# Keeping the even batches' transposed keys in device memory for the second attention

**Profiler page.** The page is one execution under the profiler, slowest core; times in us unless marked ns, Lnnn a source line. Parts: engine busy times, 40 slices in busy tenths (PEclk is TensorE's granted clock), DMA queues, the critical chain, the costliest instruction groups (busy, mean ns, idle before and its releaser), DMA issues.

```text
span 1227.4 us, 34103 instructions
## 1 busy us (share of the span) xinstructions
PE 1162.0 (95%) x13540; PEld 924.6 (75%) x13540; DVE 805.8 (66%) x2198; ACT 801.8 (65%) x1443; POOL 635.0 (52%) x630
## 2 busy tenths in 40 slices
PE   5379999999999999999999999989899999999998
PEld 4269999999999999999999988734688888344443
DVE  2157777777777777777777775352676772687776
ACT  3157777777777777777777765231566562899997
POOL 1178878888888888888888874082011100000000
PEclk8579999999999999999999999676999997899999
DMA  6663444344444434444444420940088740000000
GB/s 157 176 187 97 103 113 115 95 115 102 115 107 108 121 93 112 101 116 113 98 120 97 112 54 3 262 93 0 7 174 174 153 101 1 1 1 9 8 1 16
DMA packets 150407, 114.49 MB, mean 93 GB/s; under 512 B 30548, under 2 KB 131336, under 8 KB 150248
## 3 DMA queue, kind: packets, MB, share of 16 engines
q1 hardware_dynamic: 149864, 111.30, 37.7%
q10 hardware_dynamic: 384, 1.00, 0.3%
HBM read 62.75 MB, written 3.07 MB: 54 GB/s over the span
## 4 chain that ended last, share of the span: by engine, by line
PE 91%; DVE 2%; DMA 2%; ACT 1%; POOL 1%; SPq 1%; issue 1%; DVEq 0%
PE ps_t L1437 24%; PE ps_o L1452 13%; PE ps_s L1427 12%; PE ps_s L879 5%; PE ps_o L851 4%; PE ps_t L653 4%; PE ps_m L1402 3%; PE ps_o L889 3%; PE ps_m L889 3%; PE ps_s L814 3%; PE ps_t L837 2%; PE ps_m L1468 2%; PE ps_t L879 1%; PE ps_s L372 1%; PE ps_o L1461 1%; PE ps_t L900 1%
## 5 line engine op out<-in xcount | busy, mean ns | idle before, releaser
L1315 DVE CUSTOM_DVE_ANT_0 sc<-ps_s,bias_sb 128x500 f32<-128x500 f32 x672 | 442.0, 675 | 197.6 <-PE ps_s L1427 193.5
L1239 ACT ACTIVATE ptT<-ps_t 125x512 f32<-125x512 f32 x672 | 382.4, 614 | 188.2 <-PE ps_t L1437 180.0
L1437 PEld LDWEIGHTS ps_t<-id_sb,sc 128*125 128x125 f32 x2688 | 401.3, 188 | 22.9 <-issue 0.2
L1437 PE MATMUL ps_t<-id_sb,sc 128*125 128x128 f32 x2688 | 405.1, 273 | 0.0
L1153 POOL TENSOR_SCALAR sc<-sc,negmax 128x1500 f32<-128x1500 f32 x224 | 340.2, 1519 | 110.8 <-DVE negmax L1323 110.6
L1427 PE MATMUL ps_s<-kst,qbd 120*128 120x500 f16 (+2 forms) x672 | 257.4, 384 | 23.3 <-POOL qbd L1138 23.2
L1452 PE MATMUL ps_o<-ptT,vp 125*32 125x112 f32 x6144 | 173.7, 261 | 0.0
L1452 PEld LDWEIGHTS ps_o<-ptT,vp 125*32 125x32 f32 x6144 | 143.0, 110 | 15.4 <-issue 0.2
L1138 POOL TENSOR_TENSOR qbd<-qs,window_sb 120x280 f16<-120x280 f16 (+2 forms) x160 | 85.5, 560 | 41.0 <-DMA qs<-q_rows 41.0
L989 DVE TENSOR_TENSOR kst<-kst 128x448 f16<-128x448 f32 x128 | 77.9, 622 | 41.2 <-ACT kst L967 40.8
L1427 PEld LDWEIGHTS ps_s<-kst,qbd 120*128 120x128 f16 (+2 forms) x672 | 67.4, 100 | 43.2 <-POOL qbd L1138 23.7
(11 more groups left out here) (214 smaller groups left out, 1600.3 us busy)
## 6 DMA issues: line engine op xcount, KB each, us to landing
kv<-in_ctx_dram SPq DMA_DIRECT2D x24, 672.0 KB
kst<-kT SPq DMA_DIRECT2D x96, 118.1 KB
kst<-hl SPq DMA_DIRECT2D x96, 118.1 KB
kvx<-in_ctx_dram SPq DMA_DIRECT2D x12, 672.0 KB
kst<-in_ctx_dram SPq DMA_DIRECT2D x12, 672.0 KB
kst<-kT SPq DMA_DIRECT2D x96, 70.9 KB
kst<-hl SPq DMA_DIRECT2D x96, 70.9 KB
normed<-in_ctx_dram SPq DMA_DIRECT2D x8, 672.0 KB
```

The lines of the kernel that those rows point to most:

```text
L1239: act.activation(turned(t, q), ps_t[0:KP, q, :].rearrange("p (c r) -> p c r", r=P), ACT.Exp).then_inc(probs, 1)
L1315: dve.tensor_tensor_reduce(out=sc[:, s, KT * j:KT * (j + 1)], in0=ps_s[:, j, 0:KT], in1=bias_sb[:, t, KT * j:KT * (j + 1)], scale=SCALE0, ...
L1437: last = pe.transpose(ps_t[0:KP, q, P * c:P * (c + 1)], sc[:, slot(n), KP * cc:KP * (cc + 1)], id_sb[:, :])
```

**Starting point.**

- median of three runs: 1225.06 us
- the profiled execution's own time: 1229.2 us
- span in the profile: 1227.4 us
- TensorE matmuls busy: 1162.0 us (95%)
- VectorE busy: 805.8 us (66%)
- ScalarE busy: 801.8 us (65%)
- GpSimd busy: 635.0 us (52%)
- mean granted clock of TensorE: 0.938
- read from and written to device memory: 62.75 MB, 3.07 MB

**Task.**

```python
x = x + tanh(g_xattn[0]) * L0_xattn(layernorm(x), ctx, ctx, bias, w_out)   # 16 heads, bias, projection
x = x + tanh(g_ffn[0])   * L0_ffn(layernorm(x), router, W1, b1, W2, b2)    # 8 experts of 64, gelu, top 2
x = x + tanh(g_xattn[1]) * L1_xattn(layernorm(x), ctx, ctx, scale)         # one head of 128
x = x + tanh(g_ffn[1])   * L1_ffn(layernorm(x), W_router, W1, b1, W2, b2)  # 8 experts of 512, relu, top 2
# L1_xattn: softmax(q @ k.T * scale) @ k, x is (32, 56, 128), ctx is (32, 1500, 128), all float32
```

**Modification.** The first attention stores `keys_T` of each even batch, both float16 halves, in a new tensor of device memory. The second attention loads those back for the even batch of a pair, two pairs ahead, and turns and splits the odd batch's keys alone. The remaining turn now stands before the last third of the value products, and the earlier one is gone from between the probabilities' turn and the first third. The score products read the loaded keys with a step that skips the padding column of each block of 126.

```diff
+        k_kept = nc.dram_tensor("k_kept", (B // 2, P, 2, KC * KE), F16)
...
+        KR = KC * KE + S2
+        k2_loaded = [ptT[:, KR * r:KR * r + KC * KE].bitcast(F16)... for r in range(2)]
+        k2_turned = [ptT[:, KR * r + KC * KE:KR * (r + 1)].bitcast(F16)... for r in range(2)]
...  in stack_keys(b, u), first attention, SyncE
+                if u == 0:
+                    sp.dma_start(k_kept[b // 2, :, :, :], keys_T[u][:, :, :]).then_inc(kept, 16)
...  in keys_out(b, j), first attention, ScalarE
+                    if b % 2 == 0:
+                        act.wait_ge(kept, 16 * (b // 2))
...  in second_attention_sync
+            def load_turned(p):
+                sp.dma_start(k2_loaded[p % 2], k_kept[p, :, :, :]).then_inc(k2_in[p % 2], 16)
...
             sp.wait_ge(attended, B)
+            sp.wait_ge(kept, 16 * NP2)
...
             for p in range(1, RING):
                 load(p, p)
-            for p in range(1, NP2 - RING + 1):
-                sp.wait_ge(pv2, p)
-                load(p + RING - 1, (p - 1) % RING)
+            sp.wait_ge(y_part, PAIRS)
+            load_turned(0)
+            sp.wait_ge(y_part, 3 * PAIRS)
+            load_turned(1)
+            for p in range(NP2 - 2):
+                if 0 < p <= NP2 - RING:
+                    sp.wait_ge(pv2, p)
+                    load(p + RING - 1, (p - 1) % RING)
+                sp.wait_ge(scored2, p + 1)
+                load_turned(p + 2)
...  in scores(p, r), TensorE
                 for j in range(TH):
-                    pe.wait_ge(k2_low, TH * (2 * p + 1) + j + 1)
+                    if j == 0:
+                        pe.wait_ge(k2_in[r], 16 * (p // 2 + 1))
+                    pe.wait_ge(k2_low, TH * p + j + 1)
                     for i, (qh, kh) in enumerate(PRODUCTS):
-                        for u in range(2):
-                            last = pe.matmul(ps_s[HALF * u:HALF * (u + 1), j, 0:KT], q2[:, r, qh, u, :],
-                                             k2T[:, r, u, kh, KT * j:KT * (j + 1)], start=i == 0, stop=i == 2)
+                        loaded = k2_loaded[r][:, kh, KTE * j:KTE * (j + 1)].rearrange("p (c k) -> p c k", k=KE)[:, :, 0:KP]
+                        for u, keys_of in enumerate((loaded, k2_turned[r][:, kh, KT * j:KT * (j + 1)])):
+                            last = pe.matmul(ps_s[HALF * u:HALF * (u + 1), j, 0:KT], q2[:, r, qh, u, :], keys_of,
+                                             start=i == 0, stop=i == 2)
...  in pair(p, w, k, left), TensorE
-                if left > 1:
-                    turn_keys(pe, w2, k2, 0, lambda j: after_probs(pe, j, p))
-
                 for c in range(KC):
                     if c == 2 * CT and left > 1:
-                        turn_keys(pe, w2, k2, 1, lambda j: after_keys(pe, j, keys_before(p) + 1))
+                        turn_keys(pe, w2, k2, lambda j: after_probs(pe, j, p))
+                    if c == 0:
+                        pe.wait_ge(ctx2_in[w][0], LOADED * (k + 1))
```

More of the change, by code:

```diff
@@ L137, in flamingo @@
         WH = E * F1 // 2
-        LATE = 4 * S2 + KC * P
+        LATE = 2 * (KC * KE + S2) + KC * P
         w1_parts = [ptT[:, LATE:LATE + WH], bias_flat[:, 2 * E * F1:2 * E * F1 + WH]]
@@ L154, in flamingo @@
         x_out = ptT[0:RT, 0:TR * D].rearrange("p (i d) -> p i d", d=D)
-        k2T = ptT[:, 0:4 * S2].bitcast(F16).rearrange("p (r u h n) -> p r u h n", r=2, u=2, h=2)
-        p2T = ptT[:, 4 * S2:4 * S2 + KC * P].rearrange("p (c n) -> p c n", n=P)
+        KR = KC * KE + S2
+        k2_loaded = [ptT[:, KR * r:KR * r + KC * KE].bitcast(F16).rearrange("p (h n) -> p h n", h=2) for r in range(2)]
+        k2_turned = [ptT[:, KR * r + KC * KE:KR * (r + 1)].bitcast(F16).rearrange("p (h n) -> p h n", h=2) for r in range(2)]
+        p2T = ptT[:, 2 * KR:2 * KR + KC * P].rearrange("p (c n) -> p c n", n=P)
         kst_f = kst[:, :, :].rearrange("p a n -> p (a n)").bitcast(F32)
@@ L273, in flamingo @@
         q2_high = sem("q2_high")
+        kept = sem("kept")
+        k2_in = [sem(f"k2_in{r}") for r in range(2)]
         k2_high = sem("k2_high")
@@ L574, in mixture0_tensor @@
                     spread_scale(pe, 2, (k - 11) // 4)
-            turn_keys(pe, 0, 0, 0, lambda j: None, range(0, 2))
+            turn_keys(pe, 0, 0, lambda j: None, range(0, 2))
             centre(pe, 2, 3)
@@ L579, in mixture0_tensor @@
             pe.wait_ge(ln_done, NQ * 2 + 3)
-            turn_keys(pe, 0, 0, 0, lambda j: None, range(2, TH))
-            turn_keys(pe, 0, 0, 1, lambda j: after_keys(pe, j, 1))
+            turn_keys(pe, 0, 0, lambda j: None, range(2, TH))
             spread_scale(pe, 2, 3)
@@ L592, in mixture0_scalar @@
                 root(act, 2, c)
-            keys_high(act, 0, 0, 0, range(0, 2))
+            keys_high(act, 0, 0, range(0, 2))
             square(act, 2, 3)
             root(act, 2, 3)
-            keys_high(act, 0, 0, 0, range(2, TH))
-            keys_high(act, 0, 1, TH)
+            keys_high(act, 0, 0, range(2, TH))
         def mixture0_vector(dve):
@@ L627, in mixture0_vector @@
             invert_std(dve, 2, 2)
-            keys_low(dve, 0, 0, 0, range(0, 2))
+            keys_low(dve, 0, 0, range(0, 2))
             copy_centred(dve, 2, 3)
@@ L631, in mixture0_vector @@
             invert_std(dve, 2, 3)
-            keys_low(dve, 0, 0, 0, range(2, TH))
-            keys_low(dve, 0, 1, TH)
+            keys_low(dve, 0, 0, range(2, TH))
             scale(dve, 2, 3)
@@ L644, in after_probs, with turn_keys @@
                 pe.wait_ge(p2_dve, p + 1)
-        def turn_keys(pe, w, k, u, free, banks=range(TH)):
-            pe.wait_ge(ctx2_in[w][u], LOADED * (k + 1))
+        def turn_keys(pe, w, k, free, banks=range(TH)):
+            pe.wait_ge(ctx2_in[w][1], LOADED * (k + 1))
             for j in banks:
@@ L652, in turn_keys, with keys_high, keys_low @@
                     cc = CT * j + c
-                    last = pe.transpose(ps_t[:, j, KP * c:KP * (c + 1)], kv2[w][u][0:KP, D * cc:D * (cc + 1)], id_sb[0:KP, 0:KP])
+                    last = pe.transpose(ps_t[:, j, KP * c:KP * (c + 1)], kv2[w][1][0:KP, D * cc:D * (cc + 1)], id_sb[0:KP, 0:KP])
                 last.then_inc(t2_raw, 1)
-        def keys_high(act, r, u, count, banks=range(TH)):
+        def keys_high(act, r, count, banks=range(TH)):
             for j in banks:
                 act.wait_ge(t2_raw, count + j + 1)
-                act.activation(k2T[:, r, u, 0, KT * j:KT * (j + 1)], ps_t[:, j, 0:KT], ACT.Copy).then_inc(k2_high, 1)
-        def keys_low(dve, r, u, count, banks=range(TH)):
+                act.activation(k2_turned[r][:, 0, KT * j:KT * (j + 1)], ps_t[:, j, 0:KT], ACT.Copy).then_inc(k2_high, 1)
+        def keys_low(dve, r, count, banks=range(TH)):
             for j in banks:
                 dve.wait_ge(k2_high, count + j + 1)
-                dve.tensor_tensor(k2T[:, r, u, 1, KT * j:KT * (j + 1)], ps_t[:, j, 0:KT], k2T[:, r, u, 0, KT * j:KT * (j + 1)],
+                dve.tensor_tensor(k2_turned[r][:, 1, KT * j:KT * (j + 1)], ps_t[:, j, 0:KT], k2_turned[r][:, 0, KT * j:KT * (j + 1)],
                                   ALU.subtract).then_inc(k2_low, 1)
@@ L670, in turned_before @@
         def turned_before(p, use):
-            return TH * (3 * p + 4 + use - (2 if p == NP2 - 1 else 0))
+            return TH * (2 * p + 2 + use - (1 if p == NP2 - 1 else 0))
         def keys_before(p):
-            return 2 * min(p + 2, NP2)
+            return min(p + 2, NP2)
         def second_attention_sync(sp):
+            def load_turned(p):
+                sp.dma_start(k2_loaded[p % 2], k_kept[p, :, :, :]).then_inc(k2_in[p % 2], 16)
             def load(p, w):
@@ L753, in second_attention_scalar @@
             exponent(0, 0)
-            for u in range(2):
-                keys_high(act, 1, u, TH * (2 + u))
+            keys_high(act, 1, TH)
             def pair(p, w, k, left, first=False):
@@ L761, in pair @@
                                    ACT.Copy).then_inc(p2_act, 1)
-                if left > 1:
-                    keys_high(act, w % 2, 0, turned_before(p, 1))
                 if left > 0:
@@ L766, in pair @@
                 if left > 1:
-                    keys_high(act, w % 2, 1, turned_before(p, 2))
+                    keys_high(act, w % 2, turned_before(p, 1))
             rounds(act, pair, NP2)
@@ L782, in second_attention_vector @@
             maximum(0)
-            for u in range(2):
-                keys_low(dve, 1, u, TH * (2 + u))
+            keys_low(dve, 1, TH)
             def pair(p, w, k, left, first=False):
@@ L793, in pair @@
                 if left > 1:
-                    keys_low(dve, w % 2, 0, TH * keys_before(p))
-                    keys_low(dve, w % 2, 1, TH * (keys_before(p) + 1))
+                    keys_low(dve, w % 2, TH * keys_before(p))
                 dve.wait_ge(probs2, p + 1)
@@ L822, in second_attention_tensor @@
             scores(0, 0)
-            for u in range(2):
```

(2 more changed lines are left out.)

**Forecast.** TensorE was taken to set the pace, with twelve pairs tied to transfer landings. Gains of 1 (tied pairs), 2.9 (two free pairs), 2 and 2.8 (first, second scores), less 1 (start-up), sum to 7.7 us: 1217 us, range 1204 to 1230.

**After the run.** The edit cost 1.8% of the run time.

The changed kernel takes 1246.88 us (median of four runs, 1245.75 to 1249.15), the kernel before on the same chip 1224.89 us: a ratio of 1.0185, with a 95% interval of 1.0163 to 1.0208. It is 22.0 us slower.

The account below looks back on a forecast made before the run.

Parts of the forecast that it names:

- That TensorE paces the kernel and the removed turn is worth 1.43 us a pair: Second attention: TensorE sets the pace; removing one of two turned key sets cuts a pair from 9.31 to 7.88 us.
- That two pairs are tied by one landing of the kept keys: Second attention, twelve pairs: two pairs take at least 7.88 + 10.5 = 18.4 us, gaining about 1 us instead of 17.
- The size of that landing: Second attention: about 10.5 us from a round's first issue, with 7.8 for context, 1.9 for kept keys, some for signalling.
- The clock: TensorE's granted clock in the second attention; the prediction's sum held no term for it.
- The start of the second attention: One key set fewer before the first scores and one before the second: an estimated 2 us and 2.8 us gained.
- The 1 us feared in start-up: Start-up may lose 1 us, while the first attention has idle DMA time for the stores.
- The strongest way to a slower kernel: Kept keys land 14 us after the round's first issue; two pairs take 21.9 us, kernel about 1237 us; slower: chance 0.17.

**Why the prediction was wrong.**

The main cause of the measured 22.0 us is the added load of the kept keys, and in it the bytes more than the order. A pair of batches needs 1.54 MB of context, and the change adds 0.77 MB of kept keys. With the kept keys of all pairs but the first two not loaded, and the context loaded as before, a pair took 7.87 us and the kernel 1200.82 us (one run), 24.1 us below the kernel before: that is the gain on TensorE. The load costs 46.1 us on top of that. 28.7 us of them stay when the kept keys are issued first in a round, so that they can't be late by their place: the kernel then took 1229.53 us, and in the limited part a pair took 10.8 us at 215 GB/s, with no pause in the transfers, against 9.31 us before the change. With half of their bytes left out as well, a pair took 9.07 us at 211 GB/s and the kernel 1211.77 us. The other 17.4 us, up to 1246.88, come from the order and moment of issue: in the change as made a round starts only at the end of a pair's products and its kept keys come last, so the DMA engines pause for 5 us of every 24 and TensorE waits for about 5 us in every second pair, with a fallen clock behind the wait.

- **That TensorE paces the kernel and the removed turn is worth 1.43 us a pair: right.** Before the change a pair took 9.31 us. With either the context loads of pairs 4 to 15 or the later loads of kept keys left out it took 7.87 us, and the kernel 1201.31 and 1200.82 us. The gain exists for TensorE alone; the transfers take it back.
- **That two pairs are tied by one landing of the kept keys: right in its form.** The prediction said that two pairs can't be shorter than a pair's TensorE work plus the time from a round's first issue to the landing, and every second pair waits in the trace. It was not the only limit: with the kept keys issued first this tie is gone, and a pair still took 10.8 us.
- **The size of that landing: the step that failed.** It was put at about 10.5 us, from 7.8 us for the context and 1.9 us for the kept keys at 405 GB/s, a rate read in a start-up stretch of 4 us in which nearly all bytes were in long rows. In the five waits between 896 and 989 us it was 12.87, 11.94, 12.60, 13.75 and 11.99 us, 12.6 on average, 2.1 us more than forecast. Without context loads the kept keys land in 4.2 us; behind them the mix moved at 241 GB/s, and the issue of the next round began at 891.18 us, 5 us before they landed. By 896 us about 2.8 MB had been moved since 884 us, more than the 2.31 MB of one round. That part of the next round went ahead of them is read from this sum and was not tried by itself.
- **The clock: a second step that failed, as the sum had no term for it.** TensorE stood idle for 5.4 us from 891.1 us, the granted clock fell from 1.00 to 0.50, that is from 2.4 to 1.2 GHz, and the scores behind the wait took 3.96 us where they took 1.90 in the same view before the change; the transposes behind them took 1.5 to 2.4 us where 1.5 is usual. The measured 23.0 us for two pairs are then 7.87 + 12.6 and a rest of about 2.5 us, nearly all of it these slower instructions, where 18.4 was forecast: 4.6 us more, 2.1 by the landing and 2.5 by the clock, six times over twelve pairs, 28 us. 1217 + 28 = 1245 us, near the measured 1246.88. The Trainium skill, "TensorE: Matmul & The Clock Gate", section "HAM oscillation — how this bites in real kernels", describes this pattern, a wait for a transfer between groups of matmuls after which each group starts at the halved clock. The trace agrees: behind six waits of 4.4 to 6.2 us the scores took 3.5 to 4.0 us. Taking this price away does not give it back, though: with 32 unused transposes put before each wait the scores behind the waits were back at 2.1 us but for one (2.96), and the kernel gained 3 us, from 1246.88 to 1243.64, within what the runs scatter, as the next pair then waited for its transfer.
- **The start of the second attention: near in the starts, too good in the gain.** 2 us before the first scores and 2.8 us before the second were estimated. Counted from the layer norm ahead of them the first came 1.3 us earlier (98.1 us behind it instead of 99.4), and the second another 2.6 us. But the second scores then ran at a granted clock of 0.50 and took 3.96 us instead of 2.38, which takes 1.6 us back. The 1 us feared in start-up did not appear, as far as single executions show it.
- **The strongest way to a slower kernel: named, and too small.** Kept keys that land after 14 us were said to give 1237 us (its own terms, 1217 us and twelve pairs at 10.9 instead of 9.2 us, give 1238). They landed after 12.6 us and the time was 1246.88: that branch had no fallen clock in it.
- **What would have shown it.** The kernel before has a DMA share of 0.81 and 167 GB/s in the second attention, from 890 to 1000 us. With a pair in 7.88 instead of 9.31 us the context alone makes an estimated 0.96 of it (0.94 and 196 GB/s were measured without the kept keys), and half as many bytes again make 1.2 even at the old pace, more than the 1.14 and 1.15 of the two kernels whose transfers never paused. The sum asked when one transfer lands; it didn't add up the bytes of a round over the time of a round.

**What to carry to other kernels.**

Before a result is kept in device memory instead of made again, divide all bytes of one round by the rate that the same mix of transfers shows in its busy stretches, and compare with the length of the round after the change, not before it: here 2.31 MB at 213 GB/s is 10.8 us, and at the 241 GB/s of the changed kernel's bursts still 9.6 us, against 7.87 us of TensorE; recomputing took 1.43 us of TensorE. If the transfer does fit, issue it at the first moment when its buffer is free, ahead of loads that are needed later; that was worth 17 us here. The Trainium skill, "DMA: Bandwidth & Descriptors", section "Rules for kernel authors", says that spreading transfers over several issuing engines adds no bandwidth, as all share the same 16 DMA engines. That was not tried here; what the runs do show, a pace that falls with the bytes, points the same way, to fewer bytes and not to another queue.

**What the runs showed of the hardware that was not expected.**

Context and kept keys together were moved at 211 and 215 GB/s on average over 87 and 107 us of unbroken transfer, in executions some 5 us longer than the median ones, though the kept keys are rows of 6048 bytes and a start-up stretch of 4 us had moved 405 GB/s. SyncE's issue of four context loads grew from 4.0 us to 8.5 and 11.0 us as the transfers filled up, so a long issue in the chain of waits need not be a limit of its own. Score products of which half read their right side with a step of 126 for every 125 columns took 374 ns (median), as did the dense ones before the change. And a faster clock was worth little while transfers set the cycle: taking the clock's fall away moved part of the wait to the next pair.
